# Front loads and a scatter without accumulation in a decoder layer with experts

### What does this kernel compute?

```python
x = _layernorm(x + _L0_attn_ref(x, Wq, Wk, Wv, Wo, bo, proj))
x = _layernorm(x + _L0_xattn_ref(x, ctx_1024, w_sim, b_sim, W_qv, b_qv))
x = _layernorm(x + _L0_ffn_ref(x, Wr1, ..., W1, b1, W2, b2))

# attention, per head
phiQ = favorplus_features(Q * scale, proj) / math.sqrt(m)     # exp features + 1e-6
phiK = favorplus_features(K * scale, proj) / math.sqrt(m)
out_heads = (phiQ @ (phiK^T V)) / (phiQ . sum(phiK) + EPS)
return merged @ Wo.T + bo

# experts
top_k_probs, top_k_indices = jax.lax.top_k(routing_probs, 2)
for e in range(E):
    x1, x2 = jnp.split(x @ W1[e] + b1[e], 2, axis=-1)
    y = (x1 * gelu_kernel(x2)) @ W2[e] + b2[e]
    output = output + y * expert_mask[:, :, e][:, :, None]
```

### What does the change do?

At the front, x is kept whole in the chip's memory: the turned x (`xT`, which now shares `hqT`'s place) comes in three transfers (tile 0, tiles 1 to 3, tiles 4 to 15); the rows for the residual come straight into `res`, in two transfers, and two more write zeros over the pad lines. GpSimd adds the bias in quarters, ahead of its first four epsilon adds. The output weights go through ScalarE's queue.

In the expert stage each (row, choice) has a row of its own in one DRAM tensor of twice the rows, so that the scatter only writes. The gather's source holds two copies of the rows, so that one index serves both. GpSimd's loop is unrolled and takes the row numbers straight from `gidx` and `sidx`; the rings have four buffers instead of two, and the scatter comes six tiles behind the gather instead of five. At the end GpSimd adds the first half of the results to the rows and VectorE the second.

```diff
-    accd = [nc.dram_tensor(f"accumulated{i}", (NT, D), F32, kind="Internal").ap() for i in range(2)]
-    x2d = nc.dram_tensor("x2_rows", (NT, D + E), F32, kind="Internal").ap()
+    RING = 4
+    yd = nc.dram_tensor("expert_rows", (2 * NT, D), F32, kind="Internal").ap()
+    x2d = nc.dram_tensor("x2_rows", (2 * NT, D + E), F32, kind="Internal").ap()
...
+        XT_PARTS = [(0, 1), (1, 4), (4, PAIRS)]
...
+            def load_xT(i):
+                first, end = XT_PARTS[i]
+                sp.dma_start(xT[:, first:end].rearrange("p t (b i) -> p t b i", b=2)[:, :, :, 0:T],
+                             a["xT"][:, first:end]).then_inc(xT_loaded[i], 16)
+
+            sp.wait_ge(xT_cleared, 1)
+            load_xT(0)
             for dst, src in CONSTS:
                 sp.dma_start(dst, src).then_inc(consts_loaded, 16)
-            def load_x(t, k):
...
+            load_xT(1)
+            sp.wait_ge(zero_made, 1)
+            for b in range(2):
+                pads = slice(b * HALF + T, (b + 1) * HALF)
+                sp.dma_start(res[pads], zero[pads].unsqueeze(1).broadcast_to([HALF - T, PAIRS, D])).then_inc(x_loaded, 16)
+                sp.dma_start(res[b * HALF:b * HALF + T],
+                             a["x"].rearrange("(t b) i d -> b i t d", b=2)[b]).then_inc(x_loaded, 16)
+            load_xT(2)
...
-            for dst in (x2d[:, 0:D], accd[0]):
-                sp.dma_start(dst.rearrange("(p t) d -> p t d", t=PAIRS), x2[:, :, :]).then_inc(d_rows_stored, 16)
+            rows2 = x2d.rearrange("(p c t) d -> p c t d", p=P, c=2)
+            for c in range(2):
+                sp.dma_start(rows2[:, c, :, 0:D], x2[:, :, :]).then_inc(d_rows_stored, 16)
...
+            pool.wait_ge(out_weights_loaded, 16 * len(OUT_CONSTS))
+            pool.wait_ge(x_loaded, 64)
+            for q in range(PAIRS // QT):
+                part = res[:, q * QT:(q + 1) * QT]
+                pool.tensor_tensor(part, part, bo_b[:, :].unsqueeze(1).broadcast_to([P, QT, D]), ALU.add).then_inc(a_x_biased, 1)
+                key_epsilon(q, q % 2)
...
-                pool.tensor_copy(gs[:, u], gidx[:, bass.ds(k, 1)]).then_inc(f_gather_index, 1)
...
-                pool.tensor_copy(ss[:, u], sidx[:, bass.ds(k, 1)]).then_inc(f_add_index, 1)
...
+            def gather(k):
+                r = k % RING
+                if k >= RING:
+                    pool.wait_ge(f_rows_turned, k - RING + 1)
+                    pool.wait_ge(f_gates_kept, k - RING + 1)
+                pool.indirect_dma_start(xg[:, r], None, x2d, bass.IndirectOffsetOnAxis(ap=gidx[:, k:k + 1], axis=0),
+                                        bounds_check=top_row, oob_is_err=False).then_inc(gathered[r], 16)
...
-                pool.indirect_dma_start(accd[u], bass.IndirectOffsetOnAxis(ap=ss[:, u], axis=0), ys[:, u], None,
-                                        bounds_check=top_row, oob_is_err=False, compute_op=ALU.add).then_inc(added[u], 16)
...
+                pool.indirect_dma_start(yd, bass.IndirectOffsetOnAxis(ap=sidx[:, k:k + 1], axis=0), ys[:, r], None,
+                                        bounds_check=top_row, oob_is_err=False).then_inc(scattered[r], 16)
...
+            for k in range(KT + LAG):
+                if k < KT:
+                    gather(k)
+                if k >= LAG:
+                    scatter(k - LAG)
...
-                pool.wait_ge(sums_loaded[q], 32)
-                pool.tensor_tensor(x2[:, part], wide[:, 0, part], wide[:, 1, part], ALU.add).then_inc(o_sum, 1)
+                pool.wait_ge(sums_loaded[0][q], 16)
+                pool.tensor_tensor(x2[:, part], x2[:, part], wide[:, 0, part], ALU.add).then_inc(o_first_sum, 1)
...
             def last_stats(q):
+                part = slice(q * QT, (q + 1) * QT)
+                dve.wait_ge(o_first_sum, q + 1)
+                dve.wait_ge(sums_loaded[1][q], 16)
+                dve.tensor_tensor(x2[:, part], x2[:, part], wide[:, 1, part], ALU.add).then_inc(o_sum, 1)
```

More of the change, by code:

```diff
@@ L112, in build @@
         b1c = sb("b1c", [P, E * 2 * FT])
-        xT = sb("xT", [P, 2, P])
-        xn_in = sb("xn_in", [P, 2, P])
         sq = sb("sq", [P, 2, 2 * P])
@@ L128, in build @@
         mgT = sb("mgT", [P, 2, P])
-        xb = sb("xb", [P, 4, P])
         wide = sb("wide", [P, 2, PAIRS, P])
         res, hqT = wide[:, 0], wide[:, 1]
+        xT = hqT
         st = sb("st", [P, PAIRS, 6])
@@ L212, in build @@
         slot_token = sb("slot_token", [P, KT])
-        gs = sb("gs", [P, 2, 1], U32)
-        ss = sb("ss", [P, 2, 1], U32)
         spare = sb("spare", [P, 1])
-        xg = sb("xg", [P, 2, D + E])
+        xg = sb("xg", [P, RING, D + E])
         gk = sb("gk", [P, KT * E])
@@ L220, in build @@
         yb = sb("yb", [P, 2, P])
-        ys = sb("ys", [P, 2, P])
+        ys = sb("ys", [P, RING, P])
         proj_loaded = sem("proj_loaded")
@@ L229, in build @@
         dve_consts = sem("dve_consts")
-        xT_loaded = [sem(f"xT_loaded{i}") for i in range(2)]
-        x_loaded = [sem(f"x_loaded{i}") for i in range(2)]
+        xT_loaded = [sem(f"xT_loaded{i}") for i in range(3)]
+        x_loaded = sem("x_loaded")
+        zero_made = sem("zero_made")
+        xT_cleared = sem("xT_cleared")
+        out_weights_loaded = sem("out_weights_loaded")
         ctx_loaded = [sem(f"ctx_loaded{i}") for i in range(CR)]
@@ L255, in build @@
         a_out = sem("a_out")
-        a_xb = sem("a_xb")
+        a_x_biased = sem("a_x_biased")
         a_res = sem("a_res")
@@ L335, in build @@
         r_experts = sem("r_experts")
-        f_gather_index = sem("f_gather_index")
-        f_add_index = sem("f_add_index")
         f_rows_turned = sem("f_rows_turned")
@@ L363, in build @@
         w1_loaded, w2_loaded = sem("w1_loaded"), sem("w2_loaded")
-        gathered = [sem(f"gathered{i}") for i in range(2)]
-        added = [sem(f"added{i}") for i in range(2)]
-        sums_loaded = [sem(f"sums_loaded{q}") for q in range(PAIRS // QT)]
+        gathered = [sem(f"gathered{i}") for i in range(RING)]
+        scattered = [sem(f"scattered{i}") for i in range(RING)]
+        sums_loaded = [[sem(f"sums_loaded{i}_{q}") for q in range(PAIRS // QT)] for i in range(2)]
+        o_first_sum = sem("o_first_sum")
         chain = sem("chain")
@@ L402, in build @@
             (wqkvT[:, 0, :], a["wqT"]), (wqkvT[:, 1, :], a["wkT"]), (wqkvT[:, 2, :], a["wvT"]),
-            (woT[:, :], a["woT"]), (bo_b[:, :], a["L0_attn_bo"].partition_broadcast(P)),
         ]
+        OUT_CONSTS = [(woT[:, :], a["woT"]), (bo_b[:, :], a["L0_attn_bo"].partition_broadcast(P))]
         LATE = [
@@ L417, in build @@
         ]
-        ATTENTION_CONSTS = 9
-        POOL_CONSTS = 20
+        ATTENTION_CONSTS = 7
+        POOL_CONSTS = 17
+        XT_PARTS = [(0, 1), (1, 4), (4, PAIRS)]
         @block.sync
@@ L446, in load_ctx @@
                     sp.dma_start(cx[cut:JP, k, b], src[cut:JP]).then_inc(ctx_loaded[k], 16)
-            sp.wait_ge(pool_consts, 2)
             for p in range(CR):
-                load_x(2 * p, 0)
-                load_x(2 * p + 1, 1)
                 load_ctx(p, p)
@@ L456, in _ @@
                 sp.dma_start(dst, src).then_inc(late_loaded, 16)
-            with sp.Fori(2 * CR, PAIRS - 1, 2) as t0:
-                for k in range(2):
-                    load_x(t0 + k, k)
             for e in range(E):
                 sp.dma_start(w1s[:, e, :], a["L0_ffn_W1"][e]).then_inc(w1_loaded, 16)
-            sp.dma_start(accd[1].rearrange("(p t) d -> p t d", t=PAIRS),
-                         zero[:, :].unsqueeze(1).broadcast_to([P, PAIRS, D])).then_inc(d_zeroed, 16)
+            for b in range(2):
+                pads = slice(b * HALF + T, (b + 1) * HALF)
+                sp.dma_start(yd.rearrange("(p n) d -> p n d", p=P)[pads],
+                             zero[pads].unsqueeze(1).broadcast_to([HALF - T, 2 * PAIRS, D])).then_inc(d_zeroed, 16)
             with sp.Fori(CR, PAIRS - CR + 1, CR) as p0:
@@ L472, in _ @@
             sp.wait_ge(d_rows_normed, PAIRS // QT)
-            for dst in (x2d[:, 0:D], accd[0]):
-                sp.dma_start(dst.rearrange("(p t) d -> p t d", t=PAIRS), x2[:, :, :]).then_inc(d_rows_stored, 16)
+            rows2 = x2d.rearrange("(p c t) d -> p c t d", p=P, c=2)
+            for c in range(2):
+                sp.dma_start(rows2[:, c, :, 0:D], x2[:, :, :]).then_inc(d_rows_stored, 16)
             sp.wait_ge(r_gates, 1)
-            sp.dma_start(x2d[:, D:].rearrange("(p t) e -> p t e", t=PAIRS), gates[:, 0]).then_inc(d_gates_stored, 16)
-            def load_sum(i, q):
-                part = slice(q * QT, (q + 1) * QT)
[L480 to L491, removed]
+            for c in range(2):
+                sp.dma_start(rows2[:, c, :, D:], gates[:, 0]).then_inc(d_gates_stored, 16)
+            sp.wait_ge(d_zeroed, 32)
+            for r in range(RING):
+                sp.wait_ge(scattered[r], 16 * ((KT - r + RING - 1) // RING))
+            for q in range(PAIRS // QT):
```

(122 more changed lines are left out.)

### What did one profiled run look like?

How to read it: one execution, slowest core, us unless ns; L and a number is a source line. 1 busy time by engine, 2 the same in 40 slices (tenths; PEclk the granted TensorE clock), 3 DMA queues, 4 the chain that set the end, 5 groups by cost and what they waited for, 6 DMA issues and landing times.

```text
span 471.2 us, 10950 instructions
## 1 busy us (share of the span) xinstructions
PE 388.4 (82%) x3227; PEld 301.4 (64%) x3228; DVE 311.4 (66%) x962; ACT 229.1 (49%) x590; POOL 176.7 (38%) x273
## 2 busy tenths in 40 slices
PE   5899899978999999999998984414989898988800
PEld 2566466565888788877876653403988788887800
DVE  2799699877666765677564366793676665665606
ACT  3455455563555455544643154532655555555504
POOL 5222232200100010000101203075599999999733
PEclk9999899999999999999999995555899999999965
DMA  5868211910456655675500505001122323223344
GB/s 136 214 152 203 55 27 38 375 58 0 133 147 191 183 137 140 183 178 156 133 1 21 160 0 170 8 6 25 25 32 36 40 37 40 35 32 40 29 128 129
DMA packets 35795, 45.17 MB, mean 96 GB/s; under 512 B 12000, under 2 KB 28896, under 8 KB 35632
## 3 DMA queue, kind: packets, MB, share of 16 engines
q1 hardware_dynamic: 29600, 40.44, 31.6%
q0 software_dynamic: 6160, 4.28, 7.1%
HBM read 38.74 MB, written 6.42 MB: 96 GB/s over the span
## 4 chain that ended last, share of the span: by engine, by line
PE 57%; DMA 10%; DVE 9%; issue 8%; POOL 7%; ACT 3%; SPq 2%; DVEq 2%; POOLq 1%; ACTq 1%
PE PS L1079 9%; PE PS L1060 9%; PE PS L1032 9%; PE PS L1007 5%; PE PS L1044 4%; PE PS L1261 4%; DMA xg<-x_rows,gs 3%; DMA accumulated<-ys,ss 3%; PE PS L967 3%; PE PS L1148 2%; DMA xT<-in_xT 2%; PE PS L998 2%; POOL accumulated L660 2%; POOL turned L623 2%; POOL ss L640 2%
## 5 line engine op out<-in xcount | busy, mean ns | idle before, releaser
L1261 PE MATMUL PS<-xgT,arena 128*128 128x128 f32 x560 | 72.1, 284 | 0.0
L1261 PEld LDWEIGHTS PS<-xgT,arena 128*128 128x128 f32 x560 | 67.9, 198 | 1.7
L660 POOL DMA_INDIRECT accumulated<-ys,ss x35 | 56.1, 1604 | 9.1 <-POOL ss L640 2.3
L765 ACT ACTIVATE mid<-PS,nm 128x500 f32<-128x500 f32 x48 | 32.0, 674 | 55.3 <-DVE nm L1414 55.3
L1401 DVE COPY turned<-PS 128x500 f32<-128x500 f32 x48 | 32.5, 677 | 37.1 <-PE PS L1032 37.0
L577 POOL TENSOR_TENSOR rm_all<-rs,nm 128x1 f32<-128x1 f32 x16 | 3.7, 231 | 133.3 <-DVE nm L1414 133.3
L1032 PE MATMUL PS<-ident,arena 125*128 125x125 f32 x384 | 51.2, 274 | 2.3 <-ACT turned L751 1.6
L1694 DVE SCALAR_TENSOR_TENSOR turned<-PS,b1c,turned 128x128 f32<-128x128 f32 x140 | 39.5, 345 | 16.1 <-ACT turned L909 12.0
L1060 PEld LDWEIGHTS PS<-arena,mid 125*64 125x64 f32 x768 | 43.0, 137 | 8.4 <-issue 8.3
L909 ACT ACTIVATE turned<-PS,b1c 128x128 f32<-128x128 f32 x140 | 40.0, 369 | 14.5 <-PE PS L1261 14.5
L1032 PEld LDWEIGHTS PS<-ident,arena 125*128 125x128 f32 x384 | 41.3, 141 | 7.4 <-issue 2.8
(11 more groups left out here) (218 smaller groups left out, 718.8 us busy)
## 6 DMA issues: line engine op xcount, KB each, us to landing
arena<-in_ctx SPq DMA_DIRECT2D x32, 672.0 KB
w1s<-in_L_ffn_W SPq DMA_DIRECT2D x8, 512.0 KB, 7.1
arena<-in_ctx SPq DMA_DIRECT2D x32, 78.0 KB
arena<-in_L_ffn_W SPq DMA_DIRECT2D x8, 256.0 KB, 4.8
wide<-accumulated SPq DMA_DIRECT2D x8, 256.0 KB, 3.8
accumulated<-zero SPq DMA_DIRECT2D x1, 1024.0 KB, 13.3
x_rows<-xnT SPq DMA_DIRECT2D x1, 1024.0 KB, 5.6
accumulated<-xnT SPq DMA_DIRECT2D x1, 1024.0 KB, 7.3
```

Of the source, the lines that this page charges most:

```text
L660: pool.indirect_dma_start(accd[u], bass.IndirectOffsetOnAxis(ap=ss[:, u], axis=0), ys[:, u], None, bounds_check=top_row, oob_is_err=False, ...
L1261: last = pe.matmul(PS[:, 1 + 2 * u + half, c * P:(c + 1) * P], w1t[:, u, half * F + c * P:half * F + (c + 1) * P], xgT[:, u], start=True, ...
```

### What were the times without the change?

| | before |
|---|---|
| time, median of 3 (lowest to highest) | 472.53 us (470.49 to 472.69) |
| the profiled execution's own time; its span | 472.99 us; 471.2 us |
| busy: PE, DVE, ACT, POOL | 388.4, 311.4, 229.1, 176.7 us |
| first epsilon add of GpSimd (L559) starts | 13.80 us |
| first gather is issued (L651) | 321.50 us |
| first up matmul of tile 0 (L1261) | 326.84 us |
| last result row scaled (L1707) | 444.95 us |
| last scatter landed | 454.86 us (450.52 + 4.34) |

### Faster or slower?

The edit saved 4.5% of the run time.

The changed kernel takes 451.18 us (median of 4 runs, 450.69 to 451.89) against 472.61 us (median of 4, 470.49 to 474.3): ratio 0.955, 95% interval 0.9509 to 0.9591. The profiled execution took 451.08 us, its span 449.4 us.

A forecast was written before the change was run, and what follows sets the result against it. GpSimd was taken to bound the expert stage before the change and TensorE after it. From 472.5 us, 13 us off the stage, 1 us off the end and 0 at the front gave 458.5 us, range 449 to 468.

The forecast's parts named there:

- GpSimd sets the pace of the expert stage, and TensorE will after the change: Expert stage: GpSimd's scatter, gather and copies fill the 3.37 us tile period; TensorE alone needs 2.85 us.
- Taking both copies off GpSimd leaves at most 2.70 us a tile (1.09 for the gather, 1.61 for the scatter), so TensorE becomes the limit: Expert stage: without index copies GpSimd needs at most 2.70 us a tile, against TensorE's 2.85 us.
- With four buffers a gather goes out early: Expert stage: four buffers let a gather be issued several tiles ahead; no separate size given.
- The stage gives 13 us (35 tiles from 3.37 to 3.0 us): Expert stage: 0.37 us saved on each of 35 tiles, 13 us, with 3.0 us allowed for remaining waits.
- The end gives 1 us: Behind the last tile: about 3 us go, four second adds on VectorE cost 2.4 us; net about -1 us.
- The front comes out even: Front: 2.8 us of waits for x go, the first epsilon add comes about 2.5 us later; net 0.
- the wait for x that the prediction counted: Front: the projection's waits for x, 2.8 us, expected to go.
- Slower, if small transfers hold the residual rows up and GpSimd keeps the period above 3.2 us: Front and expert stage: rows held up 10 us or more, only 6 us given back; about 476 us, slower 0.07.

### Why was the prediction right, and where its terms were off?

The main cause: in the expert stage GpSimd took 3.43 us a tile and TensorE needs 2.79; the change brought GpSimd to 2.66, and the stage now goes at TensorE's pace. On average the scatters follow each other after 2.78 us, where it was 3.32 before, with the last few, which have no gather between them, faster than the rest. The accumulating scatter was the largest part. With its add put back into the changed kernel the time went from 451.2 to 460.9 us; with the add and GpSimd's two index copies put back one execution took 471.1 us, and its scatters followed each other after 3.29 us, although the rings still had four buffers. The kernel before with nothing but the change's front took 469.3 us.

- *GpSimd sets the pace of the expert stage, and TensorE will after the change.* Right. Before, GpSimd's gaps in a tile of mid-stage were 0.16 to 0.17 us, and TensorE's weight loads stood 14.7 us for gathers from 326 to 428 us; after, the chain of waits is TensorE's.
- *Taking both copies off GpSimd leaves at most 2.70 us a tile (1.09 for the gather, 1.61 for the scatter), so TensorE becomes the limit.* This step failed, and that 2.70 us came out close to the measured 2.66 us was luck. The sum left out the 0.30 us behind each of the two instructions and kept the adding scatter's 1.61 us. With the add put back and both copies away GpSimd needs 1.04 + 0.30 + 1.58 + 0.30 = 3.22 us a tile, still more than TensorE's 2.79. Only because the scatter without the add holds GpSimd for 1.02 us did TensorE become the limit. The copies alone, put back, cost nothing (451.6 us), as 2.83 us a tile is still level with TensorE; put back on top of the add they cost 10.2 us (460.9 to 471.1, the latter one execution).
- *With four buffers a gather goes out early.* Right: rings of two put back, with the lag of five, cost 6.8 us (458.0 us), since a gather then waits for the tile two before it. So the parts do not add up, as one would expect if whichever is longest of GpSimd's time, the ring's round trip and TensorE's time counts.
- *The stage gives 13 us (35 tiles from 3.37 to 3.0 us).* Too small: from the first up matmul to the last scaled row it gave 121.7 - 102.2 = 19.5 us, or 3.48 to 2.92 us a tile. The time before was read up to 444.95 us, the last scaled row on the chain, while the last of all came at 448.55 us; that is 3.6 us of the 6.5 us missing. The rest is the 3.0 us, which proved 2.92.
- *The end gives 1 us.* The net came out: from the last scaled row to the end of the span it took 22.65 us before and 21.89 us after, 0.8 us less. The two sides were each somewhat larger than forecast. The last landing fell by 2.25 us (4.34 to 2.09), where about 1 us had been expected, and the way from the last scaled row to the last scatter's issue by 1.4 us (1.97 to 0.56). Against it the rest of the end took 2.9 us more, not 2.4. Three of the second adds on VectorE lie in the chain, with 1.92 us. The chain's first add on GpSimd starts 5.3 us behind the landing instead of 3.2: it is now that of the second quarter, and all loads wait for all scatters. The first quarter's statistics, 1.3 us, have left the chain.
- *The front comes out even.* Mis-sized on both sides: the front alone, on the kernel before, gave 2.0 us. The first epsilon add started 2.25 us later than before (16.05 us; 2.5 expected), but only 1.25 us of that reached the feature matmuls of tile 2. The gain was more than the wait for x that the prediction counted. Behind that wait, at tile 8, TensorE before worked at a granted clock of 0.59 from 49 to 53 us, between its levels of 1.2 and 2.4 GHz, where after it had 1.00; between tiles 2 and 8 alone 1.25 + 1.85 = 3.1 us were gained.
- *Slower, if small transfers hold the residual rows up and GpSimd keeps the period above 3.2 us.* Neither came. The rows landed 7.4 us after their issue, and the scatters followed each other after 2.78 us.

The sum, 458.5 us, lay 7.3 us above the measured 451.2 us and inside its range. In the two profiled executions the gain was 21.8 us where 14 were forecast: 6.5 us too little for the expert stage, 1.6 for what lies ahead of it, 0.2 too much for the end.

The Trainium skill's page "DMA: Bandwidth & Descriptors" (section "SWDGE vs HWDGE vs iDMA") says that accumulating during a transfer is to be had only from GpSimd's queue. The traces agree as far as they go: all 35 adding scatters were issued by GpSimd, about 1.6 us each, and the plain indirect ones that took their place were still issued there, at 1.02 us; no run issued either from another engine.

### What carries over to other kernels?

When an engine issues indirect transfers in a loop, add up its own time per turn, gaps included, and set it against the time per turn of the engine that should be the limit: work taken off counts only down to that. The two index copies were worth 10.2 us while the add was there (one execution) and nothing without it. An accumulation in a scatter can be replaced by rows of its own for each writer and one more add at the end; here the add in the scatters cost 9.7 us, and the adds at the end took 1.9 us of the chain. A deeper ring pays only where the issuing engine has slack: with the add and the copies in place the scatters followed each other after 3.29 us on four buffers and 3.31 us on two. Without the add four buffers, with the longer lag, gave 6.8 us, or 8.4 us with the copies still there.

### What was not expected of the hardware?

The add in an indirect scatter of 128 rows of 512 B costs on the issuing side, not only on the way. It holds GpSimd for 1.58 us against 1.02 us when the add alone is put back, and the last landing takes 2.72 us against 2.09 (4.34 us in the kernel before). The Trainium skill's page "DMA: Bandwidth & Descriptors" (section "Anatomy of one DMA") calls descriptor generation a small, variable part of a transfer's fixed cost. No run here splits the time for which a transfer holds GpSimd into descriptor generation and the rest, but the whole of it was not small: gather and scatter together held GpSimd for 2.05 us of the 2.66 us of a tile without a wait.

TensorE's granted clock fell in some executions and not in others, after the same work. From 101 to 105 us it was 0.73, between the levels of 1.2 and 2.4 GHz, in the profiled execution of the changed kernel, and 1.00, the 2.4 GHz level, in the run with the accumulation back, with the engine busy 7.70 and 7.73 of the 9 us before. This is the row of the changed kernel and then that of the other, by stretch (us, then busy time and instructions of PE, PEld, DVE, ACT, POOL, then the clock, the share of the DMA engines and GB/s):

```profile
101.00:105.00 4.00, 2.85 (x15) 1.99 (x15) 1.93 (x7) 2.34 (x5) 0.00 (x0) 0.73 0.00 0
```

```profile
101.00:105.00 4.00, 2.83 (x20) 1.84 (x21) 2.38 (x8) 2.62 (x5) 0.00 (x0) 1.00 0.01 2
```

Twelve similarity matmuls took 3.58 us in the first and 2.69 us in the second, the eight matmuls ahead of them 1.81 and 1.07 us, and the changed kernel's lead over the kernel before fell from 2.23 us (99.81 and 97.58 us, the chain's same ScalarE step) to 0.61 us (114.69 and 114.08 us). With the new front alone, in an execution in which the clock stayed at 1.00 there, the lead at that point was still 2.1 us (112.55 us). So of a difference between two profiled executions some 1.6 us can be this. Why the clock falls in one execution and not in the next stays open.
